# One semaphore for two halves of a state, and fill and heavy steps from the first step on

### What does this kernel compute?

```python
# recurrence
xW = jnp.einsum('ntd,dh->nth', x, Wx) + b
def step(prev_h, xw_t):
    next_h = jnp.tanh(xw_t + prev_h @ Wh)
    return (next_h, next_h)
_, hs = jax.lax.scan(step, h0, jnp.swapaxes(xW, 0, 1))
# experts, on x_flat = the 2048 states
logits = x_flat @ gate_w.T
top_v, top_i = jax.lax.top_k(logits, K)                  # K = 2, then softmax
hidden = jax.nn.silu(x_flat @ wge.T) * (x_flat @ wue.T)
acc + we[:, None] * (hidden @ wde.T)                     # for each expert
# out = x + ffn(recurrence(x, cond_1024))
```

### What does the change do?

The low half and the early high half count on one semaphore, so `state_products` has one wait (`made_before` gives the count) and `low_weights` none. The fill, up to 14 units, runs in every step and no longer only where a tile may be, and the six steps filled to 24 units are steps 32 to 37 instead of 240 to 245. GpSimd's scatters take their pace from the float32 states.

```diff
--- before.py
+++ after.py
@@ -275,7 +275,7 @@
         s_pre = sem("preact")
         s_hi = sem("h_hi")
         s_h32 = sem("h_full")
-        s_lo = sem("h_lo")
+        s_next = sem("h_lo_and_early_h_hi")
         s_lg = sem("logits")
         s_tr = sem("rows_turned")
         s_rows = sem("rows_copied")
@@ -324,6 +324,10 @@
 
         def h32_at(n):
             return xw[(n + 1) % 3][:, 2 * P:2 * P + 2 * B]
+
+        def made_before(n):
+
+            return n - FIRST + 1 + min(n, N - LEAD) - FIRST
 
         def seeds(n):
 
@@ -488,8 +492,9 @@
             def state_products(n):
 
                 leads = n + LEAD < N
-                pe.wait_ge(s_hi, min(n + LEAD, N) - FIRST + 1)
-                pe.wait_ge(s_lo, n - FIRST + 1)
+                if n == FIRST:
+                    pe.wait_ge(s_hi, LEAD + 1)
+                pe.wait_ge(s_next, made_before(n))
                 for m in range(2):
                     for k in range(2):
                         mv = two(col(lo, n - 1, k), col(hi, n + LEAD - 1, k)) if leads else None
@@ -504,7 +509,6 @@
 
             def low_weights(n):
 
-                pe.wait_ge(s_hi, n - FIRST + 1)
                 for m in range(2):
                     for k in range(2):
                         mm = product(before(n, m), wh_lo, m, k, col(hi, n - 1, k))
@@ -676,8 +680,7 @@
                 if p >= -1 and o in X_TURN_AT:
                     turn_x(p + 1, X_TURN_AT.index(o))
                     units += 4
-                if p >= 0:
-                    keep_warm(free_cols(o), (FIRST_UNITS if n < START + FIRST_STEPS else UNITS) - units)
+                keep_warm(free_cols(o), (FIRST_UNITS if n < FIRST + FIRST_STEPS else UNITS) - units)
 
 
             pe.wait_ge(s_c, 1)
@@ -733,8 +736,7 @@
                 finish_pair(p, eb)
 
             g = NBLK - 1
-            pe.wait_ge(s_hi, T + 1)
-            pe.wait_ge(s_lo, T + 1)
+            pe.wait_ge(s_next, made_before(N))
             logits(g % 2, g)
             finish_pair(NPAIR - 1, expert(NPAIR - 1, 1))
             for part in range(2):
@@ -825,11 +827,11 @@
                 act.wait_ge(s_st[c % RING], 16 * (c // RING + 1))
                 act.activation(w_hi_cols[:, cols], half_stage(n), ACT.Copy, scale=SCALE).then_inc(s_ch, 1)
 
-            def hi_of(n):
+            def hi_of(n, made):
 
                 i, c = state_at(n)
                 src = preact(n).rearrange("p (c b) -> p c b", c=2)
-                act.activation(hi[:, i, :, c:c + B], src, ACT.Tanh, scale=1 / SCALE).then_inc(s_hi, 1)
+                act.activation(hi[:, i, :, c:c + B], src, ACT.Tanh, scale=1 / SCALE).then_inc(made, 1)
 
             def step(blk, i, tt):
                 n = blk * STEPS + tt
@@ -839,7 +841,7 @@
                 act.wait_ge(s_pre, n - FIRST + 1)
                 act.activation(h32_at(n), preact(n), ACT.Tanh, scale=1 / SCALE).then_inc(s_h32, 1)
                 if n + LEAD < N:
-                    hi_of(n + LEAD)
+                    hi_of(n + LEAD, s_next)
                 if p >= 0:
                     half, w = divmod(o, HALF_T)
                     if p == 0 and o == SILU_AT[0]:
@@ -879,7 +881,7 @@
             act.copy(hi[:, 0, :, R - B:R], h0[:]).then_inc(s_hi, 1)
             for n in range(FIRST, FIRST + LEAD):
                 act.wait_ge(s_zh, n - FIRST + 1)
-                hi_of(n)
+                hi_of(n, s_hi)
             for n in range(FIRST, N):
                 step(n // STEPS, n // STEPS % 2, n % STEPS)
 
@@ -1170,7 +1172,7 @@
                 v.wait_ge(s_h32, n - FIRST + 1)
                 v.tensor_tensor(lo[:, i, :, B * tt:B * tt + B],
                                 h32_at(n).rearrange("p (c b) -> p c b", c=2),
-                                hi[:, i, :, B * tt:B * tt + B], ALU.subtract).then_inc(s_lo, 1)
+                                hi[:, i, :, B * tt:B * tt + B], ALU.subtract).then_inc(s_next, 1)
                 if seeds(n):
 
                     v.wait_ge(s_zh, LEAD + 3 * blk + tt - first(blk) + 1)
@@ -1217,7 +1219,7 @@
             v.scalar_tensor_tensor(out=wh_lo[:], in0=wh_sb, scalar=SCALE, in1=wh_hi[:],
                                    op0=ALU.mult, op1=ALU.subtract).then_inc(s_prep, 1)
             v.wait_ge(s_hi, 1)
-            v.tensor_tensor(lo[:, 0, :, R - B:R], h0[:], hi[:, 0, :, R - B:R], ALU.subtract).then_inc(s_lo, 1)
+            v.tensor_tensor(lo[:, 0, :, R - B:R], h0[:], hi[:, 0, :, R - B:R], ALU.subtract).then_inc(s_next, 1)
             v.wait_ge(s_gate, 32)
             v.tensor_scalar(gate_hi[:], gate_sb, SCALE, None, ALU.mult).then_inc(s_prep, 1)
             v.wait_ge(s_prep, 4)
@@ -1328,7 +1330,7 @@
 
                 half, k = divmod(n, 2)
                 if at is not None:
-                    pool.wait_ge(s_hi, at - FIRST + 1)
+                    pool.wait_ge(s_h32, at - FIRST - 1)
                 pool.wait_ge(s_rt, RT * blk)
                 pool.indirect_dma_start(rows_dram, bass.IndirectOffsetOnAxis(ap=slot[:, half, k:k + 1], axis=0),
                                         rows[half * R:(half + 1) * R, k, :], None).then_inc(s_sc, 16)
```

### What does the profiler show before the change?

One profiled execution on the slowest core, in us unless ns is written; L12 is line 12 of the kernel. 1 busy time (PEld: TensorE's weight loads), 2 busy tenths in 40 slices (PEclk: granted clock), 3 DMA queues, 4 the chain that ended last, 5 costly groups with the idle time before them and its releaser, 6 DMA issues.

```text
span 936.3 us, 42989 instructions
## 1 busy us (share of the span) xinstructions
PE 785.4 (84%) x17106; PEld 668.3 (71%) x17106; DVE 443.5 (47%) x2572; ACT 480.5 (51%) x2839; POOL 137.9 (15%) x134
## 2 busy tenths in 40 slices
PE   6454454799999999999989999999999999998795
PEld 4343343677787787778778777778778778888794
DVE  4666667353444444343444445353444434344552
ACT  4766767454544455454544545454544545454443
POOL 1000001002020201102020111212020111113323
PEclk7555555699999999999999999999999999897998
DMA  4666666301110111111111111111011111101121
GB/s 131 180 191 170 184 174 176 117 20 26 20 29 17 34 17 28 24 20 26 21 31 20 26 21 28 23 26 26 15 31 20 23 29 22 20 16 32 30 32 22
DMA packets 35635, 49.09 MB, mean 52 GB/s; under 512 B 5713, under 2 KB 22097, under 8 KB 35409
## 3 DMA queue, kind: packets, MB, share of 16 engines
q1 hardware_dynamic: 27200, 36.53, 14.3%
q0 software_dynamic: 7968, 9.58, 7.1%
q10 hardware_dynamic: 272, 0.26, 0.1%
HBM read 35.57 MB, written 12.88 MB: 52 GB/s over the span
## 4 chain that ended last, share of the span: by engine, by line
PE 77%; issue 8%; DVE 6%; ACT 6%; DMA 1%; another core or an unknown queue 1%; POOLq 0%; ACTq 0%; DVEq 0%
PE bank L470 36%; PE bank L593 23%; PE bank L615 11%; DVE state L1171 5%; ACT bank L840 4%; PE bank L624 2%; PE bank L452 1%; PE bank L572 1%; PE bank L564 1%; DMA arena<-w_all 1%; PE bank L690 1%; ACT w_hi L826 1%; DVE w_lo L1146 1%; PE bank L533 0%
## 5 line engine op out<-in xcount | busy, mean ns | idle before, releaser
L1171 DVE TENSOR_TENSOR state<-bank,state 128x4 f16<-128x4 f32 x1024 | 166.4, 163 | 443.3 <-ACT bank L840 426.9
L840 ACT ACTIVATE bank<-bank 128x4 f32<-128x4 f32 x1024 | 161.8, 158 | 400.0 <-PE bank L470 394.0
L470 PE MATMUL bank<-state,wh_hi 128*128 128x4 f16 (+1 forms) x4204 | 252.8, 165 | 131.4 <-DVE state L1171 111.9
L470 PEld LDWEIGHTS bank<-state,wh_hi 128*128 128x128 f16 x4204 | 190.7, 98 | 240.1 <-ACT state L832 185.7
L470 PE MATMUL bank<-state,wh_lo 128*128 128x2 f16 x4096 | 247.0, 164 | 0.3 <-issue 0.3
L470 PEld LDWEIGHTS bank<-state,wh_lo 128*128 128x128 f16 x4096 | 178.8, 97 | 0.9
L832 ACT ACTIVATE state<-bank 128x4 f16<-128x4 f32 x1024 | 174.6, 171 | 2.8 <-PE bank L470 2.7
L593 PE MATMUL bank<-x_T,w_hi 128*128 128x128 f16 (+1 forms) x1856 | 155.5, 207 | 3.5 <-issue 1.9
L615 PE MATMUL bank<-arena,w_hi 128*128 128x128 f16 (+1 forms) x1600 | 142.3, 210 | 0.7 <-issue 0.7
L593 PE MATMUL bank<-x_T,w_lo 128*128 128x128 f16 (+1 forms) x928 | 138.8, 207 | 0.0
L593 PE MATMUL bank<-arena,w_hi 128*128 128x128 f16 (+1 forms) x1344 | 132.8, 215 | 2.5 <-issue 1.6
(11 more groups left out here) (141 smaller groups left out, 1027.8 us busy)
## 6 DMA issues: line engine op xcount, KB each, us to landing
arena<-w_all SPq DMA_DIRECT2D x96, 256.0 KB, 2.9
xrow<-expert_rows SPq DMA_DIRECT2D x82, 66.0 KB
early<-xT SPq DMA_DIRECT2D x17, 128.0 KB
expert_rows<-pad SPq DMA_DIRECT2D x8, 132.0 KB, 3.0
expert_rows<-rows,slot POOLq DMA_INDIRECT x64
out<-y_sb,place_wide POOLq DMA_INDIRECT x30
out<-y_sb,place_now POOLq DMA_INDIRECT x20, 3.1
arena<-wh_in ACTq DMA_DIRECT2D x1, 256.0 KB, 4.1
```

The lines of the kernel that those rows point to most:

```text
L470: return pe.matmul(out, w[:, k, m * P:(m + 1) * P], moving, start=False, stop=False, skip_group_check=True)
L840: act.activation(h32_at(n), preact(n), ACT.Tanh, scale=1 / SCALE).then_inc(s_h32, 1)
L1171: v.tensor_tensor(lo[:, i, :, B * tt:B * tt + B], h32_at(n).rearrange("p (c b) -> p c b", c=2), hi[:, i, :, B * tt:B * tt + B], ALU.subtra ...
```

### How fast was the old version?

| | before |
|---|---|
| time, median of 3 | 938.45 us |
| the profiled execution: its own time / its span | 938.1 us / 936.3 us |
| TensorE matmul (PE) busy | 785.4 us (84%) |
| VectorE (DVE) / ScalarE (ACT) busy | 443.5 / 480.5 us |
| granted TensorE clock in 50 to 80 us, 140 to 170 us | 0.50, 0.50 |
| granted TensorE clock in 190 to 210 us, 300 to 500 us | 1.00, 0.99 |
| PE busy share in 110 to 140 us; in 300 to 500 us | 15.21 of 30 us; 186.13 of 200 us |

### What was predicted before the run?

The prediction took the recurrence's latency, not TensorE's work, to bound the kernel where the change acts. 938.45 us less 0.9 (clock) and 0.2 (heavy steps) gave 937.3 us, with nothing for the joined semaphore; range 929 to 941 us.

### What happened to the run time?

The edit saved 6.9% of the run time.

| | before | after |
|---|---|---|
| time | 938.19 us (median of 4) | 873.35 us (median of 4; 872.17 to 875.47) |
| ratio, 95% interval | | 0.9306 (0.928 to 0.9331) |
| span of the profiled execution | 936.3 us | 870.4 us |
| start of the first low half of a state | 10.9 us | 10.9 us |
| start of the first expert tile (step 240) | 177.9 us | 165.6 us |

The kernel is 64.8 us faster. The change wins in both stages: the 208 early steps are 12.3 us shorter (0.06 us each), and the 816 steps with tiles take 623.7 us where they took 680.1 (0.07 us each). Behind the last step nothing is won: 81.1 us where it was 78.3. The six heavy steps take 1.7 us back, and apart from them ten steps took over 1 us in this trace, where it was six before.

A forecast was written before the change was run, and what follows sets the result against it.

The forecast's parts named there:

- the wait taken away: Early high half's wait ahead of the state's products: met 0.11 us before the one that counts, so nothing expected from it.
- 10 ns a step: DVE to TensorE hop of 0.15 us: if part is the second wait, 10 ns in 1,024 steps would be 10 us.
- the doubled clock in the early steps: The 202 early steps behind the six heavy ones: doubled clock gives back 0.005 us a step, 0.9 us in all.
- way to end slower: Fill colliding with early products, or heavy steps not lifting the clock: 208 steps cost 0.03 us more each, 6 us; 944 us.
- The heavy steps: Six heavy steps moved from the first tile to the start: 1.7 us saved there, 1.5 us added here, net gain 0.2 us.
- The scatter's later wait: The scatter waits two steps longer, off the path; no amount for it in the sum.

### Why was the prediction wrong?

- **The main cause.** In the kernel before, TensorE's products waited on two semaphores, and the late wait, for the low half, stood alone on an event instruction ahead of them, while the products carried the wait met sooner. From the low half's end to the products' start that took 0.147 us (the median over 1,023 steps of the serial chain), of which the event instruction itself ran for 0.05. Joining the semaphores leaves one wait, carried by the products, and 0.058 us. With the two waits only written in the other order, and nothing else changed, the kernel took 884.41 us instead of 943.79 (0.9378, 0.9352 to 0.9405); with a long met wait added to the changed kernel, so that the late one stood alone again, it took 943.07 us (one time) beside 943.79 for the kernel before.
- **The step that failed.** The prediction said that the wait taken away was met 0.11 us before the one that counts and would therefore be worth nothing. It asked which wait is met last, and not which instruction carries it. It had seen that VectorE to TensorE took 0.15 us where ScalarE to VectorE took 0.03, and named 10 ns a step as what might be won; the traces show about 90 ns at this hop (0.147 to 0.058 us), of which about 80 arrive in an ordinary step: the four products now take 0.12 us up to the next group where they took 0.10, and products to tanh 0.29 us where it was 0.28. Over all steps it is 0.06 to 0.07 us, which makes up the 64.8 us. The range of 929 to 941 us had room for the 10 ns and not for this.
- **What remains of the gain.** About 7 of the 64.8 us go with having no event instruction at all: with a long met one added to the changed kernel, the late wait being on the products, the ratio was 0.938 (0.9355 to 0.9405) against 0.9306 (0.928 to 0.9331) without it. The ordinary steps don't show it (0.70 us with and without). In a pair of kernels without the fill, one with the two waits swapped and one with the joined semaphore, 7.5 us of the difference lie in the steps longer than 1 us; why they grow stays open.
- **The fill.** The prediction gave 0.9 us to the doubled clock in the early steps, 0.005 us each. With the joined semaphore alone, clock at 0.50 and no fill, the ratio was 0.930 (0.9275 to 0.9325); with the fill 0.9306: nothing is left that can be measured, though the ordinary early step falls from 0.71 to 0.70 us. With the old waits the fill and the moved heavy steps made the kernel 0.5% slower (1.005, 1.0034 to 1.0065). Its ordinary early step was 0.78 us, as forecast, but the clock fell in places and the filled steps there took 0.94 us, about 1.1 us in one such place; that this is the whole of the 5 us isn't shown. The fill doesn't cost this each time: the changed kernel with its late wait made to stand alone has it too, and took 943.07 us (one time) beside 943.79. The prediction's way to end slower was a fill that collides with the state's products in 208 early steps, 6 us; with the old waits the loss of 5 us came out near that in size, but the ordinary filled step had no collision (0.78 us), and the long ones stand in single places where the clock had fallen.
- **The heavy steps.** Predicted were 1.5 us paid at the start. From the first products to those of step 38 it was 6.64 us (10.34 to 16.98) where it had been 4.94 (10.35 to 15.29): 1.7 us paid, where 1.7 us were to be saved at the first tile. With the old waits and the fill, six steps from the first tile on took 4.65 us where they had taken 6.39, so 1.7 us were saved. That term was right in kind and near in size.
- **The scatter's later wait** was held to be off the path; no run took it alone. It is in the kernel with the joined semaphore and no fill, which has the whole gain (0.930), so it can't have cost much.

### What carries over to other kernels?

On a serial chain, look at which instruction carries the wait that is met last. Where an instruction needs two waits, let it carry the late one itself and leave the one met early to the event instruction (here the wait written first in the source stayed on the products), or join both on one semaphore: here the order of two source lines was worth 6% and joining them another 0.7%. A hop between engines that takes much longer than the other hops of the same chain (0.15 us beside 0.03) was the sign here, and it is worth its multiple of the steps even if the wait that seems superfluous was met earlier.

### What did the runs show of the hardware?

- An event instruction that holds the late wait costs TensorE about 0.09 us between the release and the first product (0.147 against 0.058 us). It starts 0.04 us after the release and runs for 0.05; the weight load follows 0.03 us later and the product 0.03 us after that. One that has been met costs none of this in an ordinary step, but the kernels that had one were 7 to 8 us longer than those that had none.
- In the kernel with the fill and the old waits TensorE had been idle for 1.50 us, from 109.0 to 110.5 us, when its clock fell from 1.00 to the lower level (0.66 in the mean of 110 to 120 us); a filled step then took 0.94 us instead of 0.78. The same kernel's clock also fell at 89.8 us, with no idle time longer than 0.31 us from 70 us on, so the idle time isn't shown to be the only cause. In the changed kernel, with steps of 0.70 us and a longest idle time of 0.88 us, it stayed at 1.00 from 20 to 160 us:

```profile
20.00:160.00 140.00, 135.50 (x2430) 99.19 (x2427) 101.63 (x471) 104.83 (x584) 10.18 (x10) 1.00 0.69 190
```

- This chain of short products hardly feels the clock: at 0.50 and without fill the step was 0.71 us, at 1.00 with the fill 0.70 us.
